# A state-space kernel on eight cores: one written place for every word of its prefix blocks, the next convolution behind the last sums, and products taken out of their steps

## The chip, the cores and the metric

The kernel runs on 8 cores of one Trainium2 chip. Its time is that of the slowest core, in device microseconds (us). Each run is compared with runs of the kernel before on the same chip.

## The reference, cut to what matters

Two layers, each `x + s * g`, with g a SiLU of a gated or low-rank network. The kernel spends most of its time in the first part of s of layer 0, a Mamba block over B = 2 sequences of 2048 tokens:

```python
xz = x @ in_proj_w
xi, z = jnp.split(xz, 2, axis=-1)
xc = lax.conv_general_dilated(xi.transpose(0, 2, 1), conv_w, window_strides=(1,), padding=[(D_CONV - 1, 0)], ...)
xc = _silu(xc + conv_b[None, :, None]).transpose(0, 2, 1)
x_dbl = xc @ x_proj_w
dt, Bm, Cm = jnp.split(x_dbl, [DT_RANK, DT_RANK + D_STATE], axis=-1)
dt = jax.nn.softplus(dt @ dt_proj_w + dt_proj_b)
def step(h, inp):
    dt_t, B_t, C_t, x_t = inp
    dA = jnp.exp(dt_t[..., None] * A)
    h = dA * h + dt_t[..., None] * B_t[:, None, :] * x_t[..., None]
    y = jnp.sum(h * C_t[:, None, :], axis=-1)
    return (h, y)
```

The state h (512 channels by 16 states) runs through the whole sequence.

## The kernel before, in words

Each core owns 256 tokens of both sequences, and computes the state at their start by itself, from all tokens ahead of them (up to 1792 a sequence, laid in reverse, with zeros where there are none). These make eight prefix blocks of 448 tokens, k = 0 to 7, four for each sequence. For each block the state's share is a sum over tokens of exp(A * later) * dt * x * B, with `later` the running sum of dt. It has 32 steps: step s is block s // 32, state n = (s % 32) // 2 and half h = s % 2 of the channels. I write 3.26 for step 26 of block 3 (state 13, half 0).

What a step takes:
- a product, `pwb` = `pdrive` (dt * x, two groups of 128 channels by 448 tokens) times the row of B of that state. For 12 of the 16 states GpSimd makes it (`pool_wb`, L788), with a row that SP's DMA has spread to all partitions (L705). For the other 4, the wide rows, TensorE spreads the row into a PSUM bank (`pe_row`, L721) and VectorE multiplies (L1010). `wide_of` says which. One PSUM bank holds the wide row, so the next one waits for both products of the last.
- two decays on ScalarE, exp(A * later) into one of three PSUM banks (`act_decay`, L879). A decay waits until the bank three decays back has been used.
- two multiply-and-accumulate instructions on VectorE, `dve_state` (L1019), each followed by a read of the accumulator.
- `pwb` is a ring of 8 steps: a product waits until the step 8 earlier is done.

Beside the steps of block b the engines make what later blocks need, in words. A word is a name and the block that it is for; the number at its end is a group g of 128 channels.
- Tokens of block b+2 (normalised by GpSimd, `xhat`, L770; transposed by TensorE, `xT`; scaled by ScalarE, `u`; zeroed at sequence ends by GpSimd, `real`, L779).
- Convolution of block b+2: TensorE `half0..3` (input product, L902), ScalarE `xi0..3` (copy out of PSUM, L814), TensorE `conv0..3` (four taps into the same bank, L909). The SiLUs `xc0..3` (L838) come with a change of ScalarE's table ahead and behind, in the next block. `half g` waits for a PSUM bank: group 0 and 1 for VectorE's `w0` and `w1` of block b+1, the others for `w2`, `w3`. `xi g` waits for `half g`; `conv g` waits for `xi g`.
- Chain of block b+1: TensorE `xp`, `dt0..3` (L919); ScalarE `dt`, `exp`, `one`, `ln`, `cor` (a softplus in five words a group, L848 to L868); VectorE `relu0..3` (L986); TensorE `sum0..3` (four pieces of two instructions each, L928, which waits for `cor`, `ln` and `relu`); VectorE `later0..3` (a small copy at L995 and a scan that reads the sum, L996) and `w0..3` (dt * x into `pdrive`, L1001). GpSimd's products of the next block wait for `w1` (h = 0) and `w3` (h = 1).
- `low` in block 3: four small instructions of VectorE (L963 to L970), once.

Each engine works its instructions off in order. The order is made in `placed` and `pe_placed`: each word has a place, a number counted in steps of the block ahead of its own; step s has place s, and the sort puts a word ahead of the step of the same place. Before, the place is that of one list (`BEFORE_ACT`, `BEFORE_PE`, `BEFORE_DVE`, `BEFORE_POOL`) plus an offset for early blocks (`LATE_TOKENS`, `LATE_CONV`, `LATE_CHAIN`, `SILU_AT`, `PLACED_AT`), by `place_of`. VectorE's two products stand right ahead of the first of their two steps (L1007 to L1010). Behind the last step the core's own 256 tokens follow (about 600 us on); some of its words already stand among the steps of block 7.

## Time and profile before

| what | us |
|---|---|
| median of 3 runs of the kernel before | 856.85 |
| the three runs | 856.13, 856.85, 864.53 |
| the profiled execution, its own time | 854.75 |
| span of the slowest core (core 1) in it | 852.9 |
| spans of the 8 cores | 847.4 to 852.9 |
| busy in the span: VectorE, TensorE, ScalarE, GpSimd | 697.4, 627.7, 616.4, 588.4 |

The span runs from the core's first instruction to its last. The profiled execution took 1.85 us more than the span of its slowest core. In the profile PE is TensorE (PEld its weight loads), DVE is VectorE, ACT is ScalarE, POOL is GpSimd, SP is the engine that issues the DMAs. First starts of the blocks' steps on VectorE: 83.4, 153.9, 214.0, 282.4, 347.9, 412.8, 475.2 and 533.6 us; the last step ends at 600.0.

### The profile page before, as it was taken

To read this page: it belongs to the slowest core of one execution; us is meant where nothing else is said; L and a number is where in the kernel's file an instruction comes from. 1 tells how busy PE (TensorE), PEld (TensorE's weight loads), DVE (VectorE), ACT (ScalarE), POOL (GpSimd) and SP (SyncE) were. 2 spreads that over 40 slices of the span, in tenths; PEclk is the share of its full clock that TensorE was granted. 3 is DMA by queue.
4 is the path that set the end of the run, shared out by engine and by line. 5 is a ranking of instruction groups with operands and counts; after the bars stand their busy time and mean duration, and the time that the engine had idled before them with its cause. 6 is when DMAs were issued, how large, how long until landed. Compare 5 with 4: busy or idle time off the path is not lost. (4 is left out here: it accounts for less than half of the span.)

```text
span 852.9 us, 8836 instructions; the slowest of 8 cores (847.4 to 852.9 us)
## 1 busy us (share of the span) xinstructions
PE 627.7 (74%) x1903; PEld 341.5 (40%) x1903; DVE 697.4 (82%) x1656; ACT 616.4 (72%) x1194; POOL 588.4 (69%) x427
## 2 busy tenths in 40 slices
...
DMA packets 42905, 50.03 MB, mean 59 GB/s; under 512 B 10391, under 2 KB 37459, under 8 KB 42852
## 3 DMA queue, kind: packets, MB, share of 16 engines
...
## 5 line engine op out<-in xcount | busy, mean ns | idle before, releaser
L788 POOL TENSOR_TENSOR pwb<-pdrive,pbrow 128x896 f32<-128x896 f32 x192 | 395.5, 2088 | 98.1 <-DVE pwb L1019 56.0
L879 ACT ACTIVATE y_ps<-plater,aneg 128x448 f32<-128x448 f32 x342 | 207.0, 624 | 65.6 <-DVE pwb L1019 59.9
L1019 DVE SCALAR_TENSOR_TENSOR pwb<-y_ps,pwb 128x448 f32<-128x448 f32 x342 | 203.2, 619 | 36.6 <-ACT y_ps L879 33.3
L879 ACT ACTIVATE unit<-plater,aneg 128x448 f32<-128x448 f32 x170 | 106.0, 624 | 21.8 <-DVE pwb L1019 21.8
L1019 DVE SCALAR_TENSOR_TENSOR pwb<-unit,pwb 128x448 f32<-128x448 f32 x170 | 105.3, 620 | 20.1 <-ACT unit L879 18.7
L1628 POOL TENSOR_TENSOR drive<-wx,rows 128x1024 f32<-128x1024 f32 x32 | 75.4, 2356 | 37.8 <-DVE unit L1861 28.5
L1861 DVE TENSOR_TENSOR_SCAN unit<-unit,drive 128x512 f32<-128x512 f32 x64 | 76.1, 1217 | 10.7 <-ACT unit L1355 7.2
L909 PE MATMUL bank<-pxi,pdiag 128*128 128x448 f32 x192 | 79.9, 562 | 0.0
L721 PE MATMUL unit<-pxp,ident 16*128 16x448 f32 x64 | 38.0, 677 | 53.1 <-DVE pwb L1010 53.1
L1010 DVE TENSOR_TENSOR pwb<-pdrive,unit 128x896 f32<-128x896 f32 x64 | 66.5, 1080 | 0.0
L902 PE MATMUL bank<-pu,w_in 128*128 128x452 f32 x96 | 48.7, 641 | 19.0 <-DVE pdrive L1001 15.0
L1107 PE MATMUL y_ps<-ident,hc 128*128 128x128 f32 x256 | 41.1, 317 | 22.1 <-DVE hc L1869 22.1
L1355 ACT ACTIVATE unit<-dt,aneg 128x256 f32<-128x256 f32 x128 | 55.0, 470 | 1.9 <-DVE carry L2450 1.1
L909 PEld LDWEIGHTS bank<-pxi,pdiag 128*128 128x128 f32 x192 | 37.9, 199 | 40.5 <-issue 40.1
L928 PE MATMUL bank<-psoft,ident 128*128 128x448 f32 x96 | 49.3, 599 | 0.0
L1107 PEld LDWEIGHTS y_ps<-ident,hc 128*128 128x128 f32 x256 | 35.0, 164 | 29.5 <-DVE hc L1869 26.4
L1869 DVE TENSOR_TENSOR hc<-unit,rows 128x512 f32<-128x512 f32 x64 | 42.0, 680 | 0.7
L721 PEld LDWEIGHTS unit<-pxp,ident 16*128 16x128 f32 x64 | 10.8, 209 | 77.9 <-issue 76.9
L928 PE MATMUL bank<-pdrive,ident 128*128 128x448 f32 x48 | 28.2, 675 | 12.0 <-ACT psoft L864 12.0
L902 PEld LDWEIGHTS bank<-pu,w_in 128*128 128x128 f32 x96 | 19.9, 217 | 42.7 <-DVE pdrive L1001 18.7
L919 PE MATMUL bank<-pxp,w_dt 16*128 16x448 f32 x48 | 29.0, 726 | 10.7 <-DVE pxp L978 10.4
L1362 ACT ACTIVATE carry<-unit 128x4 f32<-128x4 f32 x61 | 9.8, 168 | 35.6 <-DVE hc L1869 35.4
...
## 6 DMA issues: line engine op xcount, KB each, us to landing
...
lora_scale<-in_L_ffn_scales_dram SPq DMA_DIRECT2D x2, 768.0 KB, 13.5
...
```

The costliest lines, as they stand in the source:

```text
L721: nc.tensor.matmul(pwide[:, 0:BLK], ident[0:NS, n:n + 1].to_broadcast([NS, P]), pxp[k % 2][0:NS, :], start=True, stop=True).then_inc(b_pe, 1)
L788: nc.gpsimd.tensor_tensor(dst, w, row, ALU.mult).then_inc(b_wb_pool, 1)
L879: nc.scalar.activation(pdecay[q % NDEC][:, 0:BLK], plater[k % 2][:, g, 0:BLK], ACT.Exp, scale=aneg[:, g, n:n + 1]).then_inc(b_decay, 1)
L902: last = t.matmul(pbank[f"conv{g}", k][:, 0:BLKX], w_in[:, j, g * P:(g + 1) * P], pu[:, j, :], start=(j == 0), stop=(j == KD - 1))
L909: last = t.matmul(pbank[name, k][:, 0:BLK], pdiag[:, g, tap, :], pxi[:, g, NTAP - 1 - tap:NTAP - 1 - tap + BLK], start=(tap == 0), stop=(t ...
L928: last = t.matmul(pbank[f"dt{g}", k][:, 0:BLK], one[:, :], part, start=(n == 0), stop=(n == 3))
L1010: v.tensor_tensor(*wb_operands(both), ALU.mult).then_inc(b_wb_dve, 1)
L1019: v.scalar_tensor_tensor(pwb[s % NWB][:, j, :], pdecay[(2 * s + j) % NDEC][:, 0:BLK], 1.0, pwb[s % NWB][:, j, :], ALU.mult, ALU.mult, accu ...
L1107: last = t.matmul(y_ps[j][:, g * P:(g + 1) * P], hc[n % NPROD][:, g * B + j, :], ident[:, :], start=False, stop=(n == NS - 1), is_transpos ...
L1355: last = a_.activation(u[:, k * TOK:(k + 1) * TOK], dt[p][:, g, :], ACT.Exp, scale=aneg[:, g, n:n + 1])
L1628: g_.tensor_tensor(drive[n % 2][:, :, :].rearrange("p (g b) t -> p g b t", b=B), wx[p][:, :, :].rearrange("p g (b t) -> p g b t", b=B), ro ...
L1861: v.tensor_tensor_scan(u[:, :], u[:, :], d, 0.0, ALU.mult, ALU.add).then_inc(S["scan_done"], 1)
```

## The change

All offsets and `place_of` go. Each word has a row with its own place for blocks 1 to 7. Which four states are wide rows stands in `WIDE`, the place of their TensorE word in `WIDE_AT`, and the places of VectorE's products in `PROD_AT`; a product is now a word, no longer part of a step. No instruction is added or left out; what changes is the order on each engine, and which of VectorE and GpSimd multiplies for some states. In the tables below some rows are left out:

```diff
-BEFORE_ACT = [("u", -25), ("xi0", -14.5), ("near", -12), ("xi1", -11.5), ("xi2", -7.5), ("xi3", -5.5),
-              ("xc0", 2), ("xc1", 2), ("xc2", 2), ("xc3", 2), ("dt0", 8), ("exp0", 8), ("one0", 9), ("dt1", 10), ("ln0", 10),
-              ("exp1", 11), ("cor0", 11), ("one1", 12), ("dt2", 13), ("ln1", 13), ("exp2", 14), ("cor1", 14),
-              ("one2", 15), ("dt3", 16), ("ln2", 16), ("exp3", 17), ("cor2", 17), ("one3", 18), ("ln3", 19),
-              ("cor3", 19), ("set", 24)]
 POOL_ONCE = [(27, ("small", 2))]
 DVE_ONCE = [(2, ("stats", 4)), (7, ("stats", 5)), (13, ("stats", 6)), (19, ("stats", 7))]
-BEFORE_POOL = [("xhat0", -37), ("xhat1", -36), ("xhat2", -35), ("xhat3", -34), ("real", -17)]
-BEFORE_PE = [("xT", -26), ("half0", -17), ("half1", -14), ("conv0", -13.5), ("half2", -10.3),
-             ("conv1", -10), ("half3", -8.3), ("conv2", -6.5), ("conv3", -4), ("xp", 5), ("dt0", 7),
-             ("dt1", 7), ("dt2", 7), ("dt3", 7), ("sum0", 12), ("sum1", 15), ("sum2", 19), ("sum3", 20)]
-BEFORE_DVE = [("xp", 6), ("relu0", 9), ("relu1", 11), ("relu2", 14), ("later0", 14), ("w0", 14), ("relu3", 17),
-              ("later1", 17), ("w1", 17), ("later2", 21), ("w2", 21), ("later3", 23), ("w3", 23), ("low", 26)]
-
-LATE_TOKENS = {2: 10, 3: 7, 4: 5, 5: 3, 6: 1}
-LATE_CONV = {2: 8.5, 3: 7, 4: 5, 5: 3, 6: 1}
-LATE_CHAIN = {1: 10, 2: 7, 3: 5, 4: 3, 5: 1}
 
 ROWS_AT = {1: NS - 2}
 
-PLACED_AT = {("half0", 1): -18, ("half1", 1): -17.5, ("half2", 1): -16.5, ("half3", 1): -16, ("conv0", 1): -12,
-             ("conv1", 1): -11, ("conv2", 1): -10, ("xi0", 1): 1.5, ("xi1", 1): 2.5, ("xi2", 1): 4, ("xi3", 1): 4.5}
-
-SILU_AT = {1: 12, 2: 8, 3: 6, 4: 4, 5: 2, 6: 2, 7: 2}
+
+ACT_AT = {
...
+    "xi0": (1.5, -6, -7.5, -9.5, -11.5, -11.5, -14.5),
...
+    "xi1": (2.5, -3, -4.5, -6.5, -8.5, -8.5, -11.5),
+    "xi2": (4, 1, -0.5, -2.5, -4.5, -4.5, -7.5),
+    "xi3": (5.5, 3, 1.5, -0.5, -2.5, -2.5, -5.5),
+    "xc0": (12.5, 9, 7, 5, 3, 3, 3),
...
+    "exp0": (18, 15, 13, 11, 9.5, 8.5, 8.5),
...
+    "ln1": (22, 20, 18.75, 16.75, 14.75, 13.75, 13.75),
+    "exp2": (22.8, 21, 19, 17, 15, 14, 14),
+    "cor1": (22.8, 21, 19, 17, 15, 14, 14),
...
+    "ln2": (24.4, 24, 22, 20, 18, 17, 17),
+    "exp3": (25.2, 24, 22, 20, 18, 17, 17),
+    "cor2": (25.2, 24.02, 22.02, 20.02, 18.02, 17.02, 17.02),
...
+    "ln3": (26.8, 26, 24, 23, 19.5, 19, 19),
+    "cor3": (26.82, 26.02, 24.02, 23.02, 20, 19.02, 19.02),
...
+}
+
+PE_AT = {
...
+    "half0": (-18, -8.4, -9.9, -11.9, -13.9, -13.9, -16.9),
+    "half1": (-17.5, -5.5, -7, -9, -11, -11, -13),
+    "conv0": (-12, -3.3, -4.8, -6.8, -8.8, -8.8, -7.8),
+    "half2": (-16.5, -1.8, -3.3, -5.3, -7.3, -7.3, -10.3),
+    "conv1": (-11, -1.5, -3, -5, -7, -7, -10),
+    "half3": (-16, 0.2, -1.3, -3.3, -5.3, -5.3, -10.28),
+    "conv2": (-14, 2, 0.5, -1.5, -3.5, -3.5, -6.5),
+    "conv3": (-4, 4.5, 3, 1, -1, -3, -3),
...
+    "sum0": (21.2, 19, 15, 15, 13, 12, 12),
+    "sum1": (23.6, 22, 20, 18, 16.5, 15, 15),
+    "sum2": (26.8, 26, 24, 22, 20, 19, 19),
+    "sum3": (27.6, 27, 25, 23, 21, 20, 20),
+}
+
+DVE_AT = {
...
+    "relu2": (22.8, 22, 20, 18, 16, 15.5, 15),
+    "later0": (22.8, 21, 19, 17, 15, 14, 14),
+    "w0": (22.82, 21.02, 19.02, 17.02, 15.02, 14.02, 14.02),
+    "relu3": (25.2, 24, 22, 20, 18, 17, 17),
+    "later1": (24.45, 23.25, 21.25, 19.25, 16.5, 16.25, 16.25),
+    "w1": (25.2, 24, 22, 20, 18, 17, 17),
+    "later2": (28.4, 28, 26, 23, 22, 21, 21),
+    "w2": (28.42, 28.25, 26.25, 24.25, 22.25, 21.25, 21.25),
+    "later3": (30, 30, 28, 26, 24, 23, 23),
+    "w3": (30.02, 30.02, 28.02, 26.02, 24.02, 23.5, 23.5),
+    "low": (32.4, 33, 31, 30, 27, 26, 26),
+}
+
+POOL_AT = {
...
+    "real": (-13, -4.5, -7, -9, -11, -11, -14),
+}
+
+WIDE = (
+    (2, 6, 10, 14),
+    (0, 4, 8, 12),
+    (3, 7, 12, 15),
+    (2, 6, 10, 14),
+    (1, 4, 10, 13),
+    (1, 5, 9, 13),
+    (1, 5, 9, 13),
+    (2, 5, 9, 13),
+)
+
+WIDE_AT = (
+    (-17, -7.5, 14, 22),
+    (-3.4, 2, 10, 18),
+    (1, 8, 18, 24),
+    (-2, 6, 13, 22),
+    (-4, 2, 14, 20),
+    (-4, 4, 12, 20.75),
+    (-4, 4, 12, 20),
+    (-2, 4, 8, 20),
+)
+
+PROD_AT = (
+    (4, 4, 12, 12, 20, 20, 26.5, 26.5),
+    (0, 0, 8, 8, 16, 16, 24, 24),
+    (6, 6, 14, 14, 24, 24, 30, 30),
+    (4, 4, 12, 12, 20, 20, 28, 28),
+    (2, 2, 8, 8, 19, 20, 26, 26),
+    (2, 2, 10, 10, 18, 18, 26, 26),
+    (2, 2, 10, 10, 18, 18, 26, 26),
+    (4, 4, 10, 10, 18, 18, 26, 26),
+)
+
...
+            return WIDE[k]
...
-            todo = [*once] + [(place_of(k, name, place), (name, k)) for k in range(1, NBLK) for name, place in front
-                              if (name, k) not in done]
+            todo = [((k - 1) * NSTEP + row[k - 1], (name, k)) for k in range(1, NBLK) for name, row in front.items()
+                    if (name, k) not in done] + [*once]
             todo += [(s, ("step", s)) for s in range(NBLK * NSTEP)]
...
-        WIDE_FIRST = {(wide_of(0)[0], 0): -17, (wide_of(0)[1], 0): -7.5, (wide_of(1)[0], 1): NSTEP - 3.4}
+        PRODUCTS = [(k * NSTEP + PROD_AT[k][NPAIR * j + h], ("product", k * NSTEP + NPAIR * n + h))
+                    for k in range(NBLK) for j, n in enumerate(wide_of(k)) for h in range(NPAIR)]
         pe_placed = sorted(
-            [(place_of(k, name, place), (name, k)) for k in range(1, NBLK) for name, place in BEFORE_PE
+            [((k - 1) * NSTEP + row[k - 1], (name, k)) for k in range(1, NBLK) for name, row in PE_AT.items()
              if (name, k) not in SET_UP_PE]
-            + [(k * NSTEP + NPAIR * n - 6, (f"wide{n}", k)) for k in range(NBLK) for n in wide_of(k)
-               if (n, k) not in WIDE_FIRST]
-            + [(place, (f"wide{n}", k)) for (n, k), place in WIDE_FIRST.items()],
+            + [(k * NSTEP + WIDE_AT[k][j], (f"wide{n}", k)) for k in range(NBLK) for j, n in enumerate(wide_of(k))],
             key=lambda t: t[0])
...
-            m = k * NWIDE + n // ROW_EVERY
+            m = k * NWIDE + wide_of(k).index(n)
...
+            if name == "product":
+                wait_wb(dve, k)
+                v.tensor_tensor(*wb_operands(k), ALU.mult).then_inc(b_wb_dve, 1)
+                return
...
             v = nc.vector
             k, n, h = s // NSTEP, s % NSTEP // NPAIR, s % NPAIR
-            if on_dve(s) and h == 0:
-                for both in range(s, s + NPAIR):
-                    wait_wb(dve, both)
-                    v.tensor_tensor(*wb_operands(both), ALU.mult).then_inc(b_wb_dve, 1)
             if on_dve(s):
                 dve.wait_ge(b_wb_dve, dve_done(s))
```

What the places come to, by engine, at the ends of blocks (`:k` is the word's block, P a product of VectorE):

```
end of block 2
 TensorE before  half1:4 conv0:4 sum2:3 wide15:2 sum3:3 half2:4 conv1:4 half3:4 wide2:3 conv2:4 conv3:4
 TensorE after   half1:4 sum2:3 wide15:2 sum3:3 conv0:4 half2:4 conv1:4 half3:4 wide2:3 conv2:4 conv3:4
 VectorE before  relu3:3 later1:3 w1:3 P2.22 P2.23 2.22 2.23 2.24 2.25 later2:3 w2:3 2.26 2.27 later3:3 w3:3 2.28
 VectorE after   later1:3 relu3:3 w1:3 2.22 2.23 P2.24 P2.25 2.24 2.25 later2:3 2.26 w2:3 2.27 later3:3 2.28 w3:3
end of block 4
 TensorE before  half0:6 half1:6 conv0:6 sum2:5 wide13:4 sum3:5 half2:6 conv1:6 half3:6 conv2:6 wide1:5 conv3:6
 TensorE after   half0:6 sum2:5 wide13:4 sum3:5 half1:6 conv0:6 half2:6 conv1:6 half3:6 wide1:5 conv2:6 conv3:6
 VectorE before  4.17 relu3:5 later1:5 w1:5 P4.18 P4.19 4.18 4.19 4.20 4.21 later2:5 w2:5 4.22 4.23 later3:5 w3:5
 VectorE after   later1:5 4.17 relu3:5 w1:5 4.18 P4.20 4.19 P4.21 4.20 4.21 later2:5 4.22 w2:5 4.23 later3:5 4.24 w3:5
 ScalarE before  4.21 xi1:6 4.22 4.23 4.24 4.25 xi2:6 4.26 4.27 xi3:6 4.28
 ScalarE after   4.22 4.23 xi1:6 4.24 4.25 4.26 4.27 xi2:6 4.28 4.29 xi3:6 4.30
end of block 5
 TensorE before  half1:7 conv0:7 sum2:6 sum3:6 wide13:5 half2:7 conv1:7 half3:7 conv2:7 conv3:7
 TensorE after   sum2:6 half1:7 sum3:6 wide13:5 half2:7 half3:7 conv1:7 conv0:7 conv2:7 wide1:6 conv3:7
```

The ends of blocks 0, 1 and 3 have TensorE's order of block 2's end (`half1`, `sum2`, `sum3`, `conv0`, `half2`, `conv1`, `half3`). In block 3, `low` stands behind step 29 instead of 28. In block 4, P4.08 and P4.09 stand ahead of step 8, where P4.10 and P4.11 stood ahead of step 10.

## Rows read from the trace of the kernel before

**Rows 1.** Windows, core 1: window, length, busy us (instructions) by engine, granted clock.
```profile
core 1: us, PE busy (x) PEld busy (x) DVE busy (x) ACT busy (x) POOL busy (x), PEclk, DMA share, GB/s
214.00:282.40 68.40, 55.06 (x121) 23.29 (x120) 53.85 (x153) 54.64 (x101) 56.91 (x35) 0.83 0.19 52
...
475.20:533.50 58.30, 30.72 (x56) 11.26 (x56) 52.65 (x154) 50.81 (x91) 49.28 (x25) 0.72 0.19 53
...
sum 516.00, PE 370.17 PEld 159.19 DVE 439.67 ACT 428.93 POOL 424.16; mean PE 46.27 PEld 19.90 DVE 54.96 ACT 53.62 POOL 53.02
```

**Rows 2.** Waits of VectorE, 83 to 600 us: total, times, longest.
```profile
DVE pwb L1019 <- ACT y_ps L879: 33.3, 27, 3.0
DVE pwb L1019 <- ACT unit L879: 18.7, 22, 2.9
DVE plater L995 <- PE bank L928: 11.6, 8, 3.9
DVE pwb L1019 <- POOL pwb L788: 4.0, 5, 1.3
DVE plater L995 <- PE unit L928: 3.4, 2, 3.2
```

**Rows 3.** Timeline of VectorE at the ends of blocks 2 and 5: start, duration.
```profile
259.42 2.08 DVE L1010 TENSOR_TENSOR pwb<-pdrive,unit 128x896 f32<-128x896 f32 x2
...
265.70 0.62 DVE L1019 SCALAR_TENSOR_TENSOR pwb<-y_ps,pwb 128x448 f32<-128x448 f32 x1 [0.22 <-ACT y_ps L879]
...
266.25 0.62 DVE L1019 SCALAR_TENSOR_TENSOR pwb<-unit,pwb 128x448 f32<-128x448 f32 x1
...
270.07 0.15 DVE L995 COPY plater<-plater 128x1 f32<-128x1 f32 x1 [3.19 <-PE unit L928]
...
271.20 0.60 DVE L1001 TENSOR_TENSOR pdrive<-unit,pxc 128x448 f32<-128x448 f32 x1
...
457.71 0.15 DVE L995 COPY plater<-plater 128x1 f32<-128x1 f32 x1 [3.24 <-PE bank L928]
```

**Rows 4.** Timeline of TensorE at the ends of blocks 2 and 4.
```profile
259.56 3.38 PE L902 MATMUL bank<-pu,w_in 128*128 128x452 f32 x4 [3.56 <-DVE pdrive L1001]
262.73 4.30 PE L909 MATMUL bank<-pxi,pdiag 128*128 128x448 f32 x8
266.87 0.92 PE L928 MATMUL unit<-pdrive,ident 128*128 128x448 f32 x2
...
275.54 3.17 PE L909 MATMUL bank<-pxi,pdiag 128*128 128x448 f32 x8
278.54 1.68 PE L902 MATMUL bank<-pu,w_in 128*128 128x452 f32 x4
...
385.07 3.38 PE L902 MATMUL bank<-pu,w_in 128*128 128x452 f32 x4 [3.46 <-DVE pdrive L1001]
```

**Rows 5.** Timeline of ScalarE: the copy `xi3`, blocks 0, 1, 2, 3, 5.
```profile
156.23 0.53 ACT L814 ACTIVATE pxi<-bank 128x452 f32<-128x452 f32 x1
...
215.50 0.53 ACT L814 ACTIVATE pxi<-unit 128x452 f32<-128x452 f32 x1
...
281.27 0.53 ACT L814 ACTIVATE pxi<-bank 128x452 f32<-128x452 f32 x1
...
342.38 0.53 ACT L814 ACTIVATE pxi<-bank 128x452 f32<-128x452 f32 x1
...
467.90 0.55 ACT L814 ACTIVATE pxi<-unit 128x452 f32<-128x452 f32 x1 [0.77 <-PE unit L902]
```

**Rows 6.** Timeline of TensorE: the word `half3`, blocks 0, 1 and 3.
```profile
153.53 1.68 PE L902 MATMUL bank<-pu,w_in 128*128 128x452 f32 x4
...
213.48 1.68 PE L902 MATMUL unit<-pu,w_in 128*128 128x452 f32 x4
...
339.78 1.68 PE L902 MATMUL bank<-pu,w_in 128*128 128x452 f32 x4
```

**Rows 7.** Timeline: GpSimd's product behind `w3`; VectorE's last instruction of `low`.
```profile
211.77 2.10 POOL L788 TENSOR_TENSOR pwb<-pdrive,pbrow 128x896 f32<-128x896 f32 x1 [7.62 <-DVE pdrive L1001]
...
343.26 1.48 DVE L970 TENSOR_SCALAR far<-far 128x4 f32<-128x4 f32 x1
```

32 lines of the change are left out of this document (10 added, 22 removed), and 27 rows, old and new, of tables (ACT_AT, DVE_AT, PE_AT, POOL_AT).

## The prediction

> **What bounds the kernel now.** I read the windows of the eight prefix blocks (0 to 7), then VectorE's waits over them, then the timelines of VectorE, TensorE and ScalarE at the end of a block. The stretch from 83 to 600 us holds 517 of the 852.9 us. In it three engines are nearly level: VectorE is busy 439.7 us, ScalarE 428.9 and GpSimd 424.2, with TensorE at 370.2 [rows 1]. None is full. Block 6, whose steps have no convolution beside them, takes 58.3 us; block 2, with nearly the same busy time of VectorE (53.9 against 52.7), takes 68.4 [rows 1]. So what can be gained is waits, up to ten us a block.
>
> VectorE's waits say which [rows 2]. ScalarE ends 52.0 us of them (33.3 + 18.7): three decay banks let it lead by one and a half steps only, so its own work (the softplus words, the four SiLUs) shows through. TensorE's sums end another 15.0 us (11.6 + 3.4, ten times, the longest 3.9): VectorE reaches `later`, the scan that reads the sum, and the sum isn't there. GpSimd ends 4.0 us.
>
> The end of block 2 shows why. VectorE idles 3.19 us, until 270.07, and then scans [rows 3]. TensorE had waited for a bank until 259.56 and ran block 4's `half1` (3.38 us) and `conv0` (4.30 us); only then, at 266.87, came the first piece of block 3's `sum2` [rows 4]. `conv0` is read by a SiLU in the next block, `sum2` at once.
>
> **TensorE's order: conv0 behind sum2 and sum3** (in the ends of blocks 0 to 4; in block 5 still later). The same words stand in the queue, nothing is added. In the row above `sum2` can start 4.3 us earlier, where VectorE's wait was 3.2. Over the stretch this frees at most the 15.0 us of rows 2. But TensorE's queue from `half1` to `half3` runs without a gap and holds the same words in either order: `half3` ends where it did, at 278.54 + 1.68 = 280.22 [rows 4], and behind it comes ScalarE's copy `xi3`, now at 281.27, 1.05 us later [rows 5]. ScalarE works in order: what VectorE gains beyond this slack, `xi3` gives back, since ScalarE waits there for `half3` with the steps' decays queued behind it. So the end of a block gains the slack of `xi3`, plus what `half1` starts earlier, plus what new places of `xi3`, of `half3`, or of work of VectorE beside them let through. The slacks (copy's start less half's end) [rows 5, 6]: block 0, 156.23 - 155.21 = 1.02; block 1, 215.50 - 215.16 = 0.34; block 2, 1.05; block 3, 342.38 - 341.46 = 0.92; block 5 none: the copy at 467.90 has ScalarE waiting 0.77 for the half.
>
> I went through each of the six word by word, from the times of before, with a step of VectorE at 1.10 us (two rows of 0.62, 0.55 from start to start), a scan with its copy at 1.1 (270.07 to 271.20), the `w` behind it at 0.5 to 0.6, a product at 1.0 [rows 3], a sum or a convolution at 3.17 and a half at 1.68 [rows 4].
> - Block 0: `later1` stands ahead of `relu3`, and `half3` ends about 0.3 sooner. 1.02 + 0.3 = 1.3.
> - Block 1: slack 0.34, and `cor3` stands behind one more step, which delays `sum3`. GpSimd idles 7.62 us for `w3` here [rows 7] and VectorE then waits for its products (part of the 4.0 of rows 2); `w3` is put behind one more step (1.1 us), which uses up what the sum's wait had cost. 0.2.
> - Block 2: `sum3` then ends at 270.9, `half3` 0.3 later than before. 1.05 - 0.3 = 0.75. Most of the 3.19 comes back at `xi3`.
> - Block 3: slack 0.92, less 0.27 for a later start of the convolutions: 0.65 on ScalarE. But `low`, some 2.3 us that only VectorE does (its last instruction takes 1.48 [rows 7]), moves from behind step 28 to behind step 29, just where ScalarE stands at `xi3`. VectorE works in that hole and ScalarE catches up: 2.4.
> - Block 4: `half1` goes behind the sums too, and `xi2`, `xi3` two steps later. TensorE is free at 385.07 - 3.46 = 381.6 [rows 4]; `sum2` waits for `cor2`, 384.0 to 387.2; `wide13` for P21, done at 388.8; `sum3` ends at 393.0, `half1` 394.7, `conv0` 397.8, `half2` 399.5, `conv1` 402.7, `half3` 404.4, before ScalarE comes to its copy. The wait of 3.9 us (the longest of rows 2) goes whole. The row `relu3`, `later1`, `w1` and two products (4.2 us with no step in it, against ScalarE's lead of 1.65) is broken up by steps, which gives 1.5 more. 5.4; less 0.9 for words at the lower clock: 4.5.
> - Block 5: `sum2` ahead of `half1`, `half3` ahead of `conv1` and `conv0`. `sum2` ends at 450.1, `half1` 451.8, `sum3` 455.8 (it waits for `cor3`), `half2` 458.5; `half3` waits for `w3` at 460.6 and ends at 462.3, 5.6 sooner than the 467.9 of [rows 5]. The wait of 3.24 goes [rows 3] and 0.4 of the softplus words: 3.6. What is late next is `conv3`, at 475.9, against the last SiLU, which I put at 476.8.
>
> Sum: 1.3 + 0.2 + 0.75 + 2.4 + 4.5 + 3.6 = 12.75.
>
> **The softplus words.** A step is drawn ahead of `ln1`, of `exp3`, of `cor2`; `later0` and `later1` go ahead of `relu2` and `relu3`, `w0` behind a step. No instruction is added. ScalarE runs almost without a gap here, so swapping its words moves VectorE's waits more than it shrinks them: -0.5 to +0.5 a block. I take 0.3, in block 6 alone, which has no convolution. `later0` is asked for one word earlier and may wait up to 0.8 for `sum0`; ScalarE's wait that stood there covers it, and without it that would be 0.8 a block.
>
> **Wide rows and products.** Blocks 2, 4 and 7 move one or two of their four rows. It stays at 8 products a block on VectorE, 1.0 each [rows 3], and 24 of 2.10 on GpSimd [rows 7]. In block 4 the pair P8, P9 now falls where VectorE waits for ScalarE: 0.5. GpSimd makes the products of steps 10, 11, 18 and 19 instead; it has 9 to 12 us of idle time a block (68.4 - 56.9, 58.3 - 49.3 [rows 1]), mostly for want of a free buffer: cost 0; without that cover 2.1 for each. `real`, two steps later on GpSimd, is a short word; only in block 0 it holds up `half0` and with it `xi0`, by 1.0, and the wait at `xi3` behind it hides that. `conv2` of block 1 ahead of `conv0` costs nothing, as the SiLUs that read both come behind all four.
>
> In all 12.75 + 0.3 + 0.5 = 13.55. I take 13, since not all of them will add. SP's loads, the first 83 us and the own chunk behind 600 us keep their order and move with the steps. The profiled execution took 854.75 us (span 852.9): 854.75 - 13 = 841.75. The median of the runs lies 2.1 above it: 843.9, forecast 844.
>
> **TensorE's clock** is the price that I can't fix. The granted clock is 0.83 in block 2 and 0.72 in block 6 [rows 1]: it alternates between 1.2 and 2.4 GHz. Behind 3.56 us of idle time `half1` took 3.38 us, elsewhere 1.68; `conv0` behind it took 4.30, another 3.17 [rows 4]. In block 4 the new order leaves TensorE idle twice (381.6 to 384.0, 387.2 to 388.8) with a sum behind each. Bounds by these rows: 0 to 1.7 for a half, 0 to 3.2 for a sum or convolution, in each of the six ends. I take 0.9, in block 4 alone, nearest to the 1.1 that `conv0` paid. The Trainium skill (TensorE: Matmul & The Clock Gate, Part 1) says that the throttled state is the default and that activity releases it; by that rule each new idle stretch would put the sums at the lower clock, where now it is `half1` and part of `conv0`. The rows agree in sign.
>
> **Rivals.**
> 1. Given back whole: the queue from `half1` to `half3` binds everywhere and only the slacks stay, 1.0 + 0.3 + 1.05 + 0.9 + 1.0 + 0 = 4.3. For it: a queue without a gap [rows 4] and no slack in block 5. Against it: in blocks 4 and 5 `xi3` or `half3` really changes place. 856.85 - 4.3 = 852.5. With its like (from 8.6 faster to 8.6 slower) 0.25.
> 2. All 15.0 us stay, and the softplus words bring 0.7 a block besides: 15 + 5 = 20, so 837. For it: VectorE is busy only 439.7 of 517. Against it: the slacks. 0.1.
> 3. Slower: the lower clock falls on the queue from `half1` to `half3` in each block. That is 17.7 us at the full clock; 7 us of it at half speed end `half3` 3.5 later, 2.5 beyond a slack of 1.0. Six ends: +15, so 872. It decides from 1 us of lateness on. It is what the rule named above would do if the new idle stretches drew the clock down each time. Against it: TensorE's idle time at a block's end stays nearly the same in sum. 0.05.
> The forecast (8.6 to 17 us gained) has 0.6.
>
> So faster by over 1%, under 848.3 (about what a measurement of this kernel can tell from no change): 0.7; within 1%: 0.25; slower: 0.05. The range is 837 to 853, from the second rival's time to the first's.
>
> **What would show it.** VectorE's wait for sums should fall from 15.0 us to under 4. `sum2` and `sum3` should stand right behind `half1` at the ends of blocks 0 to 3, `conv0` behind them. ScalarE should wait 1 to 3 us for `half3` ahead of `xi3` there, and hardly in 4 and 5. The time from a block's first step to the next's should fall most in blocks 4 and 5 (64.9 and 62.4 us now, about 60 and 59 then) and not in block 1. TensorE's busy time should stay within 10 us of 370. It is wrong if the waits for sums vanish and the end of the stretch moves by less than 8; if ScalarE's waits grow among the softplus words; or if a block's granted clock falls well below 0.8.

## The result, and the profile after

The changed kernel took 837.52 us (median of 4 runs, 835.64 to 838.73), the kernel before beside it 860.69 (4 runs, 856.13 to 865.09). The ratio is 0.9729, 95% interval 0.9659 to 0.98: faster. The forecast was 844 in a range of 837 to 853. The runs of before fall into two groups, near 856 and near 865, of which only one of the first was profiled (the last section shows a part behind the prefix blocks that has two lengths), so I compare profiled executions block by block. By these the gain is 854.75 - 838.67 = 16.1 us, where the prediction had 13.

Block lengths, from a block's first step on VectorE to the next block's, median of the 8 cores, us (the last column is the stretch from step 0.00 to the end of step 7.31; its median is taken by itself, and the blocks' medians don't add up to it, because a block's longer form, of which the last section speaks, falls on different cores in different blocks):

| kernel | 0 | 1 | 2 | 3 | 4 | 5 | 6 | 7 | stretch |
|---|---|---|---|---|---|---|---|---|---|
| before | 69.8 | 60.0 | 68.3 | 65.5 | 64.8 | 62.4 | 58.4 | 66.5 | 514.9 |
| after | 67.9 | 60.0 | 64.7 | 62.7 | 59.2 | 58.2 | 57.9 | 64.9 | 497.8 |
| gain | 1.9 | 0.0 | 3.6 | 2.8 | 5.6 | 4.2 | 0.5 | 1.6 | 17.1 |
| forecast | 1.3 | 0.2 | 0.75 | 2.4 | 5.0 | 3.6 | 0.3 | 0 | 13.55 |

The longest stretch of any core went from 516.6 (core 1) to 500.5 (core 2), 16.1 us as in the totals. Ahead of the stretch the cores take 80 to 84 us in both kernels, behind it 252 to 254 before and 250 to 256 after. The windows of core 1, the core of [rows 1], after the change, for block 2, block 6 and the sum over all eight:

```profile
core 1: us, PE busy (x) PEld busy (x) DVE busy (x) ACT busy (x) POOL busy (x), PEclk, DMA share, GB/s
...
212.40:277.10 64.70, 53.00 (x124) 22.67 (x123) 53.39 (x154) 54.88 (x101) 57.44 (x36) 0.87 0.26 55
...
457.20:515.10 57.90, 35.07 (x67) 13.72 (x66) 52.85 (x156) 50.96 (x91) 50.90 (x26) 0.74 0.24 53
...
sum 495.60, PE 364.10 PEld 158.14 DVE 440.10 ACT 429.68 POOL 425.07; mean PE 45.51 PEld 19.77 DVE 55.01 ACT 53.71 POOL 53.13
```

VectorE, ScalarE and GpSimd are busy for the same times as in [rows 1], within 1 us. So the gain is waits. TensorE is busy 6 us less with the same work, and block 2's granted clock is 0.87 where it was 0.83: that is the first sign of what the prediction missed.

Waits of VectorE on the slowest core (5), 83 to 590 us: total, times, longest. They answer to [rows 2].

```profile
DVE pwb L1093 <- ACT y_ps L953: 37.1, 38, 2.9
DVE pwb L1093 <- ACT unit L953: 12.1, 15, 2.9
DVE pwb L1093 <- POOL pwb L862: 3.3, 4, 1.0
DVE pxp L1056 <- PE unit L990: 2.8, 1, 2.8
...
DVE plater L1073 <- PE bank L1002: 2.1, 2, 1.4
```

The 15.0 us of waits for sums on core 1 are 2.1 on this core and 1.4 on core 1. The fourth row is one wait of 2.8 us for `xp`, on some cores (see the last section); before, core 1 waited 0.5 for it.

The end of block 2 on TensorE, core 1, against [rows 4]: `half1`, the first piece of `sum2`, the wide row, the first piece of `sum3`, `conv0`, `half2`, `conv1`, `half3`.

```profile
257.88 1.78 PE L976 MATMUL bank<-pu,w_in 128*128 128x452 f32 x4 [2.23 <-DVE pdrive L1079]
259.50 0.91 PE L1002 MATMUL unit<-pdrive,ident 128*128 128x448 f32 x2
...
262.60 1.01 PE L795 MATMUL unit<-pxp,ident 16*128 16x448 f32 x2
263.55 1.02 PE L1002 MATMUL bank<-pdrive,ident 128*128 128x448 f32 x2
...
266.66 3.17 PE L983 MATMUL bank<-pxi,pdiag 128*128 128x448 f32 x8
269.66 1.68 PE L976 MATMUL unit<-pu,w_in 128*128 128x452 f32 x4
271.18 3.17 PE L983 MATMUL bank<-pxi,pdiag 128*128 128x448 f32 x8
274.19 1.68 PE L976 MATMUL bank<-pu,w_in 128*128 128x452 f32 x4
```

Each sum is four such pieces. The order is as forecast, and the queue still runs without a gap. But `half1` took 1.78 us and not 3.38, and `conv0` 3.17 and not 4.30. From `half1` to the end of `half3` it is 275.87 - 257.88 = 18.0 us, before 280.22 - 259.56 = 20.7 [rows 4]. I had taken that length as fixed. The idle time ahead of `half1` was 2.23 us instead of 3.56.

ScalarE and VectorE then still wait a little, as forecast; the copy `xi3` and step 3.00:

```profile
275.90 0.55 ACT L888 ACTIVATE pxi<-bank 128x452 f32<-128x452 f32 x1 [0.91 <-PE bank L976]
```

```profile
277.08 0.62 DVE L1093 SCALAR_TENSOR_TENSOR pwb<-y_ps,pwb 128x448 f32<-128x448 f32 x1 [1.12 <-ACT y_ps L953]
```

### The profile page after: what moved, and what is told of

It reads as the page before. It is cut to its first block and busy times, and to the rows that moved or that the text cites. A ratio compares the mean times of both kernels' runs of the same rounds, so it can differ in the third digit from the quotient of the medians.

```text
span 836.9 us, 8836 instructions; the slowest of 8 cores (829.3 to 836.9 us)
## 1 busy us (share of the span) xinstructions
PE 624.1 (75%) x1903; PEld 341.7 (41%) x1903; DVE 698.2 (83%) x1656; ACT 617.7 (74%) x1194; POOL 588.1 (70%) x427
## 5 line engine op out<-in xcount | busy, mean ns | idle before, releaser
L1093 DVE SCALAR_TENSOR_TENSOR pwb<-unit,pwb 128x448 f32<-128x448 f32 x170 | 105.1, 618 | 13.1 <-ACT unit L953 12.1
L983 PE MATMUL bank<-pxi,pdiag 128*128 128x448 f32 x192 | 75.5, 540 | 0.0
L1036 DVE TENSOR_TENSOR pwb<-pdrive,unit 128x896 f32<-128x896 f32 x64 | 66.6, 1080 | 0.0
L795 PE MATMUL unit<-pxp,ident 16*128 16x448 f32 x64 | 36.1, 647 | 34.4 <-DVE pwb L1036 34.4
L1002 PE MATMUL bank<-psoft,ident 128*128 128x448 f32 x96 | 52.1, 629 | 0.0
L983 PEld LDWEIGHTS bank<-pxi,pdiag 128*128 128x128 f32 x192 | 36.0, 189 | 37.1 <-issue 36.7
L976 PE MATMUL bank<-pu,w_in 128*128 128x452 f32 x96 | 44.1, 589 | 8.5 <-DVE pdrive L1079 5.4
L993 PE MATMUL bank<-pxp,w_dt 16*128 16x448 f32 x48 | 34.1, 841 | 16.3 <-DVE pxp L1056 12.6
L795 PEld LDWEIGHTS unit<-pxp,ident 16*128 16x128 f32 x64 | 10.2, 197 | 57.7 <-issue 56.4
L1002 PEld LDWEIGHTS bank<-psoft,ident 128*128 128x128 f32 x96 | 21.6, 225 | 23.3 <-issue 23.3
## 6 DMA issues: line engine op xcount, KB each, us to landing
lora_scale<-in_L_ffn_scales_dram SPq DMA_DIRECT2D x2, 768.0 KB, 12.1
```

The costliest lines, as they stand in the source:

```text
L795: nc.tensor.matmul(pwide[:, 0:BLK], ident[0:NS, n:n + 1].to_broadcast([NS, P]), pxp[k % 2][0:NS, :], start=True, stop=True).then_inc(b_pe, 1)
L983: last = t.matmul(pbank[name, k][:, 0:BLK], pdiag[:, g, tap, :], pxi[:, g, NTAP - 1 - tap:NTAP - 1 - tap + BLK], start=(tap == 0), stop=(t ...
L1002: last = t.matmul(pbank[f"dt{g}", k][:, 0:BLK], one[:, :], part, start=(n == 0), stop=(n == 3))
L1036: v.tensor_tensor(*wb_operands(k), ALU.mult).then_inc(b_wb_dve, 1)
L1093: v.scalar_tensor_tensor(pwb[s % NWB][:, j, :], pdecay[(2 * s + j) % NDEC][:, 0:BLK], 1.0, pwb[s % NWB][:, j, :], ALU.mult, ALU.mult, accu ...
```

## The experiments

All are read by block lengths, in the table's units. Totals stand beside them with the ratio to the kernel before and its interval where there is one, but in the profiled executions the part behind the stretch takes anything from 250 to 266 us, so the totals rank the kernels only roughly.

| kernel | 0 | 1 | 2 | 3 | 4 | 5 | 6 | 7 | stretch |
|---|---|---|---|---|---|---|---|---|---|
| `pe_order_alone` | 67.9 | 61.1 | 65.7 | 63.4 | 64.2 | 59.0 | 58.6 | 66.5 | 505.2 |
| `pe_order_undone` | 80.0 | 62.3 | 66.3 | 66.6 | 65.5 | 60.4 | 57.4 | 64.9 | 523.7 |
| `wide_undone` | 69.0 | 60.9 | 65.8 | 62.9 | 59.9 | 59.2 | 58.1 | 66.5 | 502.4 |
| `half0_twice` | 72.5 | 61.6 | 65.3 | 63.8 | 63.5 | 61.2 | 57.9 | 66.5 | 511.3 |
| `words_undone` | 68.0 | 61.6 | 65.5 | 63.8 | 60.7 | 59.0 | 57.7 | 65.4 | 502.9 |
| `xi_block4_back` | 68.0 | 60.6 | 64.8 | 62.8 | 62.6 | 59.8 | 58.1 | 64.9 | 501.8 |
| `xi_later` | 68.0 | 59.1 | 64.5 | 63.7 | 62.0 | 58.2 | 57.7 | 64.9 | 497.9 |
| `half3_back` | 68.1 | 60.2 | 64.8 | 62.7 | 59.2 | 60.5 | 57.5 | 64.9 | 498.6 |
| `half3_first` | 68.5 | 62.6 | 64.4 | 63.4 | 59.2 | 58.2 | 57.9 | 64.9 | 501.0 |
| `half3_first_twice` | 70.0 | 60.8 | 64.7 | 63.4 | 59.1 | 58.2 | 57.9 | 64.9 | 499.4 |
| `pairs_wide7_back` | 68.9 | 60.9 | 65.8 | 62.9 | 59.2 | 58.2 | 57.9 | 66.5 | 500.4 |
| `low_back` | 67.9 | 60.2 | 64.7 | 61.7 | 59.0 | 58.3 | 57.9 | 64.9 | 494.9 |

**TensorE's order alone**: the kernel before with the new places of TensorE's words (its wide rows keep their old ones). The old offsets are written as rows here, and two of the changed rows are shown.

```diff
-    "conv0": (-12, -5.0, -6.5, -8.5, -10.5, -12.5, -13.5),
+    "conv0": (-12, -3.3, -4.8, -6.8, -8.8, -8.8, -7.8),
...
-    "half3": (-16, 0.2, -1.3, -3.3, -5.3, -7.3, -8.3),
+    "half3": (-16, 0.2, -1.3, -3.3, -5.3, -5.3, -10.28),
```

> The kernel before with TensorE's new order of halves, convolutions and sums alone; ScalarE, VectorE, GpSimd, wide rows and products as before. Theory 1 (TensorE's order carries the gain, and the queue that no longer idles before half1 keeps the full clock): VectorE's wait for sums falls from 15.0 us to under 5, blocks 2, 4 and 5 shorten by 2 to 4 us each, and 9 to 14 of the 16 us measured in the profile are there. What is missing is missing in blocks 2 and 4, where xi2 and xi3 come back to their old places and ScalarE waits for half3. Theory 2 (the softplus words of ScalarE and VectorE carry it): at most 5 us of gain, since xi3 gives back what the sums free.

Measured 853.39 us (ratio 0.9903, 0.9872 to 0.9933). The stretch gains 9.7 of the 17.1 us, in blocks 0 (1.9), 2 (2.6), 3 (2.1) and 5 (3.4), but in block 4 only 0.6, and block 1 is 1.1 longer. VectorE's waits for decays, core 1:

```profile
DVE pwb L1093 <- ACT y_ps L953: 41.6, 32, 3.0
DVE pwb L1093 <- ACT unit L953: 19.5, 24, 2.9
```

There is no wait for sums on this core any more, and those for ScalarE's decays are 61.1 us, where they were 52.0 [rows 2]. In the median of the 8 cores the first went from 14.7 to 0.6, the second from 52.3 to 61.5 (and to 50.3 in the kernel after). So the order frees the 15 us, 9 of them come back as waits for ScalarE, and the other edits take those away. The end of block 2 shows the clock too: `half1` and the first piece of `sum2`, core 1.

```profile
257.07 2.30 PE L976 MATMUL bank<-pu,w_in 128*128 128x452 f32 x4 [2.64 <-DVE pdrive L1079]
259.16 1.70 PE L1002 MATMUL unit<-pdrive,ident 128*128 128x448 f32 x2
```

Here the lower clock still falls on part of `half1` and on two pieces of `sum2`. From `half1` to the end of `half3` it is 19.7 us, between the 20.7 of before and the 18.0 of after.

**TensorE's order undone**: the kernel after with the old places of TensorE's words.

```diff
-    "conv0": (-12, -3.3, -4.8, -6.8, -8.8, -8.8, -7.8),
+    "conv0": (-12, -5.0, -6.5, -8.5, -10.5, -12.5, -13.5),
...
-    "sum1": (23.6, 22, 20, 18, 16.5, 15, 15),
+    "sum1": (23.6, 22, 20, 18, 16, 15, 15),
```

> The kernel after with TensorE's old places of xT, half, conv, xp, dt and sum; all else as after. Theory 1: the waits for sums return (over 12 us) and the time is within 4 us of the kernel before (over 850 where the kernel before has 856 to 860). Theory 2: half or more of the gain stays, under 848.

Measured 872.73 us (1.0102, 1.0084 to 1.0119), slower than before. The stretch loses 25.9 us, 12.1 in block 0 alone. VectorE's waits for sums there, core 1:

```profile
DVE plater L1073 <- PE bank L1002: 24.2, 10, 8.5
...
DVE plater L1073 <- PE unit L1002: 4.1, 3, 3.2
```

So undoing one part doesn't measure its share: the other words have moved around the new order (28.3 us of waits for sums, where before had 15.0). The same caution holds for `wide_undone` and `words_undone`.

**Wide rows and products undone**: `WIDE`, `WIDE_AT` and the products' places of before.

```diff
-    (4, 4, 12, 12, 20, 20, 26.5, 26.5),
+    (4, 4, 12, 12, 20, 20, 28, 28),
...
-    (2, 2, 8, 8, 19, 20, 26, 26),
+    (2, 2, 10, 10, 18, 18, 26, 26),
...
-    (4, 4, 10, 10, 18, 18, 26, 26),
+    (2, 2, 10, 10, 18, 18, 26, 26),
```

> The kernel after with the old wide rows, their old TensorE places, and each pair of products again right ahead of its first step. My forecast had 0.5 us for it, and block 4's broken row of products 1.5 us besides: 2 us slower than after, in block 4, and nothing elsewhere. Theory 2b: block 7 (66.5 before, 64.9 after), which I had down for nothing, goes back to 66.5, and block 2 (68.4 to 64.7) loses part of its gain, 4 us or more in all.

Measured 852.44 us (0.9865, 0.9845 to 0.9884). The stretch loses 4.6: blocks 0, 1, 2 and 5 about 1 each, block 4 0.7 (expected 2), block 7 1.6 (forecast 0), as the second theory had it. A step in block 7 shows part of it: VectorE waits for step 7.09's decay (first row; `wide_undone`, core 1) 3.01 us, in the kernel after (second fence, core 1) 1.89.

```profile
536.33 0.62 DVE L1093 SCALAR_TENSOR_TENSOR pwb<-y_ps,pwb 128x448 f32<-128x448 f32 x1 [3.01 <-ACT y_ps L953]
```

```profile
529.77 0.62 DVE L1093 SCALAR_TENSOR_TENSOR pwb<-y_ps,pwb 128x448 f32<-128x448 f32 x1 [1.89 <-ACT y_ps L953]
```

**Half0 twice**: the kernel before, in which `half0` of blocks 2 to 7 is computed twice into the same bank. Nothing is left out and no order is changed; TensorE does more, just ahead of its idle time.

```diff
-                for j in range(KD):
+                for again in range(2 if g == 0 and k >= 2 else 1):
+                    for j in range(KD):
```

> The kernel before, where half0 of blocks 2 to 7 is computed twice into the same bank (the same values): 1.5 us of work more on TensorE, in the idle stretch ahead of half1. If the clock is what made half1 and conv0 slow (3.38 and 4.30 us at block 2's end, 1.68 and 3.17 at the full clock), they run at the full clock now, half1 to half3 takes 18 us instead of 20.7, and blocks 2 and 4 are 2 to 3 us shorter although TensorE does more: 3 to 8 us faster in all. If the clock plays no part, the time is the same or up to 3 us longer.

Measured 859.72 us (0.9944, 0.9908 to 0.9981). With 24 matrix instructions more it isn't slower, as the theory of the clock had it. Block 0, where TensorE was busiest (61.0 of 70.5 us before, core 1), loses 2.7 and block 1 1.6; but blocks 2, 3, 4 and 5 gain 3.0, 1.7, 1.3 and 1.2. The end of block 2 on TensorE, core 1: `half0` twice, `half1`, `conv0`, `half3`.

```profile
255.94 3.20 PE L903 MATMUL bank<-pu,w_in 128*128 128x452 f32 x8
261.08 1.78 PE L903 MATMUL bank<-pu,w_in 128*128 128x452 f32 x4 [1.95 <-DVE pdrive L1002]
262.70 3.17 PE L910 MATMUL bank<-pxi,pdiag 128*128 128x448 f32 x8
...
277.39 1.68 PE L903 MATMUL bank<-pu,w_in 128*128 128x452 f32 x4
```

The idle time ahead of `half1` is 1.95 us instead of 3.56 [rows 4], `half1` and `conv0` take 1.6 and 1.1 us less, and `half3` ends 18.0 us after `half1`'s start instead of 20.7: the same 18.0 as in the kernel after, with the old order. That `half1` and `conv0` met the lower clock was thus worth 2.7 us of block 2.

**Softplus words undone**: the places of before for ScalarE's `dt` to `cor` and VectorE's `relu`, `later`, `w`.

```diff
-    "ln3": (26.8, 26, 24, 23, 19.5, 19, 19),
+    "ln3": (26.8, 26, 24, 22, 20, 19, 19),
...
-    "later1": (24.45, 23.25, 21.25, 19.25, 16.5, 16.25, 16.25),
+    "later1": (25.2, 24, 22, 20, 18, 17, 17),
```

> The kernel after with the old places of ScalarE's dt, exp, one, ln, cor and of VectorE's relu, later, w; TensorE's order, the copies, wide rows and products as after. My forecast gave these words -0.5 to +0.5 us a block: the prefix stretch (497.8 us by the median core in the kernel after) stays within 3 us. Theory 2, that they carry a real part: the stretch grows by 6 us or more, 1 us a block or more in blocks 1 to 6.

Measured 852.82 us (0.9886, 0.9827 to 0.9946). The stretch loses 5.1: 1.6, 0.8, 1.1, 1.5 and 0.8 in blocks 1 to 5, 0.5 in block 7, and nothing in block 6, the only one in which I had seen a gain. That lies between the two theories, the first with at most 3 us and the second with 6 or more. VectorE's waits for decays, core 1, in `words_undone` (first fence) and in the kernel after (second):

```profile
DVE pwb L1093 <- ACT y_ps L953: 37.4, 31, 2.9
DVE pwb L1093 <- ACT unit L953: 18.8, 21, 2.9
```

```profile
DVE pwb L1093 <- ACT y_ps L953: 38.4, 39, 2.9
DVE pwb L1093 <- ACT unit L953: 12.1, 15, 2.9
```

56.2 against 50.5 us; in the median of the cores 58.5 against 50.3. Where the waits stand, block 3 of `words_undone` shows. VectorE's rows of words (`relu`, `later` and `w` with no step between them) stand ahead of steps 3.17 and 3.20, and two steps behind each, at 3.19 and 3.22, VectorE waits for ScalarE (core 1).

```profile
313.23 0.62 DVE L1093 SCALAR_TENSOR_TENSOR pwb<-unit,pwb 128x448 f32<-128x448 f32 x1 [0.69 <-ACT unit L953]
...
321.33 0.62 DVE L1093 SCALAR_TENSOR_TENSOR pwb<-unit,pwb 128x448 f32<-128x448 f32 x1 [0.63 <-ACT unit L953]
```

In the kernel after both waits are gone and the one ahead of step 3.16 is 0.46 instead of 0.93. `later0`, asked for sooner, costs 0.67 back: its scan waits.

```profile
308.30 1.08 DVE L1074 TENSOR_TENSOR_SCAN plater<-pones,bank 128x448 f32<-128x448 f32 x1 [0.67 <-issue]
```

So the loss comes behind rows of words with no step between them. ScalarE's and VectorE's words weren't undone apart.

**The copies xi of block 4's end at their old places**, `near` with them:

```diff
-    "xi1": (2.5, -3, -4.5, -6.5, -8.5, -8.5, -11.5),
-    "xi2": (4, 1, -0.5, -2.5, -4.5, -4.5, -7.5),
-    "xi3": (5.5, 3, 1.5, -0.5, -2.5, -2.5, -5.5),
+    "xi1": (2.5, -3, -4.5, -6.5, -8.5, -10.5, -11.5),
+    "xi2": (4, 1, -0.5, -2.5, -4.5, -6.5, -7.5),
+    "xi3": (5.5, 3, 1.5, -0.5, -2.5, -4.5, -5.5),
```

> The kernel after with the four copies xi0 to xi3 of block 4's end two steps earlier, where they stood before. If xi is what gives the freed time back, ScalarE stands 2 to 4 us before half3 there and block 4 (59.2 us) grows by 2 to 4, to 61 to 63, and no other block changes by more than 0.5. If the giving back is no matter of xi, block 4 stays at 59.2 (or 61.9, which some cores show already).

Measured 854.03 us (0.9882, 0.9834 to 0.993). Block 4 loses 3.4 (two cores 6.0), as expected; but block 5 also loses 1.6 and block 1 0.6, which I had not expected. ScalarE waits there 4.87 us ahead of `xi1`, core 1:

```profile
385.56 0.55 ACT L888 ACTIVATE pxi<-bank 128x452 f32<-128x452 f32 x1 [4.87 <-PE bank L976]
```

The order of TensorE alone gives block 4 only 0.6, and without the copies' new places 3.4 of its 5.6 us are lost: there the two edits belong together. Which copy waits I had wrong: it is `xi1`, since `half1` stands behind both sums, and not `xi3`.

**The copies xi2, xi3 two steps later in blocks 0 to 3**, to see whether ScalarE's waits there still cost:

```diff
-    "xi3": (5.5, 3, 1.5, -0.5, -2.5, -2.5, -5.5),
+    "xi3": (5.5, 5, 3.5, 1.5, -0.5, -2.5, -5.5),
```

> The kernel after with the copies xi2 and xi3 two steps later at the ends of blocks 0 to 3 too, as they stand in block 4. ScalarE waits 12.5 us for halves ahead of these copies in the kernel after. If they are what limits, blocks 1, 2 and 3 shorten by 1 to 2.5 us each and the time falls by 3 to 6 us below the kernel after. If GpSimd (which waits for w3) or the convolutions behind xi3 bind instead, the stretch stays at 497.8 or grows, by up to 2 us a block where conv3 comes too late for the SiLU.

Measured 847.41 us (0.9836, 0.9762 to 0.991). Blocks 1 and 2 gain 0.9 and 0.2, block 3 loses 1.0, block 4 loses 2.8, and the stretch doesn't move (497.9). ScalarE's waits for halves fell from 14.1 to 6.8 us on core 1 all the same. Block 4's 2.8 is its longer form, on seven cores instead of three. The one core with both blocks 1 and 4 short took 496.0, the three such cores of the kernel after 495.4 to 495.7. So the theory that these waits are what is left to gain is wrong.

**Half3 of block 5's end behind conv1 again**:

```diff
-    "conv0": (-12, -3.3, -4.8, -6.8, -8.8, -8.8, -7.8),
+    "conv0": (-12, -3.3, -4.8, -6.8, -8.8, -8.8, -10.29),
...
-    "half3": (-16, 0.2, -1.3, -3.3, -5.3, -5.3, -10.28),
+    "half3": (-16, 0.2, -1.3, -3.3, -5.3, -5.3, -8.3),
```

> The kernel after with TensorE's half3 at the end of block 5 behind conv0 and conv1 instead of ahead of them. By my forecast half3 then ends some 6 us later and ScalarE's xi3 stands for it: block 5 grows from 58.2 by 1.5 to 3.5 us, of which VectorE's products hide some. If the place of half3 is of no account, under 0.5.

Measured 850.06 us (2 runs, no interval). Block 5 loses 2.3, as ScalarE waits for the half (core 1):

```profile
452.12 0.55 ACT L888 ACTIVATE pxi<-unit 128x452 f32<-128x452 f32 x1 [3.84 <-PE unit L976]
```

**Half3 ahead of conv1 in blocks 0 to 3 too**, a try at a version faster than the kernel after:

```diff
-    "half3": (-16, 0.2, -1.3, -3.3, -5.3, -5.3, -10.28),
+    "half3": (-16, -1.6, -3.1, -5.1, -7.1, -5.3, -10.28),
```

> The kernel after with the last half of a convolution, half3, ahead of conv1 at the ends of blocks 0 to 3 (four places of TensorE, nothing else). In the kernel after ScalarE still waits there for half3 ahead of its copy xi3, 0.9 to 1.8 us each, and VectorE's first steps behind it wait 1.1 to 3.3 us. w3, for which half3 waits, is done 0.5 us or more before conv1 starts, so half3 can end about 2.9 us sooner and conv1, which nobody reads for several steps, later. Theory (what still binds a block's end is the queue of TensorE from half1 to half3, so an end gains what ScalarE's wait at xi3 shows): those four waits go from about 5 us in sum to under 1, and blocks 0 to 3 get shorter by 0.8 to 1.5 us each, 3 to 5 us in all, stretch 493 to 495 against 497.8. Rival (ScalarE's waits there are only where its lead is spent, and its decays or GpSimd's products are late next): the waits at xi3 go, but the waits of VectorE move to the steps behind and the stretch stays within 1 us of 497.8.

Measured 850.73 us (0.981, 0.9711 to 0.9908). The theory is wrong, and the rival is right that the waits move; but the stretch is 3.2 longer (501.0), where the rival had it within 1. In block 1's end the wait at `xi3` is gone, and VectorE then waits at steps 2.02, 2.03 and 2.04 for GpSimd (`half3_first`, core 1):

```profile
215.84 0.62 DVE L1093 SCALAR_TENSOR_TENSOR pwb<-y_ps,pwb 128x448 f32<-128x448 f32 x1 [0.86 <-POOL pwb L862]
...
218.43 0.62 DVE L1093 SCALAR_TENSOR_TENSOR pwb<-unit,pwb 128x448 f32<-128x448 f32 x1 [1.42 <-POOL pwb L862]
...
220.47 0.62 DVE L1093 SCALAR_TENSOR_TENSOR pwb<-y_ps,pwb 128x448 f32<-128x448 f32 x1 [0.86 <-POOL pwb L862]
```

In the kernel after (core 1) it waited 2.23 us for ScalarE at 2.02 and 0.87 for GpSimd at 2.04, 3.10 in all where `half3_first` has 3.14; both wait another 0.87 at 2.05:

```profile
216.90 0.62 DVE L1093 SCALAR_TENSOR_TENSOR pwb<-y_ps,pwb 128x448 f32<-128x448 f32 x1 [2.23 <-ACT y_ps L953]
...
220.16 0.63 DVE L1093 SCALAR_TENSOR_TENSOR pwb<-y_ps,pwb 128x448 f32<-128x448 f32 x1 [0.87 <-POOL pwb L862]
```

GpSimd had been idle 7.82 us for `w3` and started the first of these products behind it:

```profile
210.79 2.09 POOL L862 TENSOR_TENSOR pwb<-pdrive,pbrow 128x896 f32<-128x896 f32 x1 [7.82 <-DVE pdrive L1079]
```

So next behind ScalarE's wait stands GpSimd's late start, within 1 us. On the best core the stretch is 495.1 (after 495.4); the median is worse because six cores, not two, show the long form of block 1.

**The same with half0 twice**: the loop of `half0_twice` added to it.

```diff
+    "half3": (-16, -1.6, -3.1, -5.1, -7.1, -5.3, -10.28),
...
+                for again in range(2 if g == 0 and k >= 2 else 1):
```

> The same with half0 of blocks 2 to 7 computed twice (the four instructions once more into the same bank, so 1.7 to 3.4 us more of TensorE a block and the same result). In the kernel before this alone shortened blocks 2, 3 and 4, because half1 and conv0 then ran at the full clock; in the kernel after the words at the lower clock near a block's end are fewer: half1 of block 3 by 0.7 us, sum2 of blocks 2, 5, 6 and 7 by 1.0 to 1.8. Theory (the clock's gain is already had with the new order): no block gets shorter by more than 0.5 us than in half3_first, and block 0 or 1 gets longer by 1 to 3, as in the kernel before; total equal or some us longer. Rival (the clock still costs at the ends of blocks): blocks 1 and 4 keep their short length on all eight cores, where in the kernel after some cores show 2.7 us more, and the slowest core is 2 to 3 us faster.

Measured 852.52 us (0.9881, 0.9811 to 0.995). Block 2 doesn't gain any more (64.7 against 64.4), so there the clock's gain is already in the new order. Against `half3_first` block 0 loses 1.5, as the theory had it, and block 1 gains 1.8, which it hadn't: the longer form of block 1 (62.6) is on no core. The median stretch is 499.4 against 501.0, the longest of any core 506.0 against 502.6. Blocks 1 and 4 don't stay short on all cores, as the rival wanted.

**Pairs of products, and block 7's wide rows, back**: `PROD_AT` of blocks 0 to 6 right ahead of the steps, with the wide rows of after; block 7 as before.

```diff
-    (4, 4, 12, 12, 20, 20, 26.5, 26.5),
+    (4, 4, 12, 12, 20, 20, 28, 28),
...
-    (2, 2, 8, 8, 19, 20, 26, 26),
+    (2, 2, 8, 8, 20, 20, 26, 26),
...
-    (4, 4, 10, 10, 18, 18, 26, 26),
+    (2, 2, 10, 10, 18, 18, 26, 26),
```

> The kernel after with VectorE's products in blocks 0 to 6 right ahead of their steps again, in pairs, but with the same wide rows as after (this changes one pair of block 0 and one product of block 4), and block 7 with the four wide rows, TensorE's places and products of before. Undoing all wide rows and products cost 4.6 us, in blocks 0, 1, 2, 4, 5 and 7. If products apart from their steps are worth something by themselves, blocks 0 and 4 get longer by 0.5 to 1 each. If it is the choice and place of wide rows, only block 7 gets longer, by 1.6. My prediction had 0.5 in block 4 from the pair that moved (state 5 to 4), which stays here, and nothing in 7. I expect block 0 within 0.5, block 4 within 0.5, block 7 back to 66.5.

Measured 857.87 us (2 runs, no interval, so the total ranks nothing), stretch 500.4. Block 7 loses its 1.6. Blocks 0, 1 and 2 lose 1.0, 0.9 and 1.1, the same as with all wide rows undone, and the only edit ahead of them is one pair of products in block 0, a step and a half later. That I hadn't expected. Blocks 4 and 5 lose nothing: 0.7 of block 4 was thus the other choice of rows (states 4 and 10 for 5 and 9) with their places on TensorE, and 1.0 of block 5, by elimination and not by a run of its own, `wide13` behind `sum3` rather than ahead of it.

**Low behind step 28 of block 3 again**:

```diff
-    "low": (32.4, 33, 31, 30, 27, 26, 26),
+    "low": (32.4, 33, 31, 29, 27, 26, 26),
```

> The kernel after with the four small instructions low of VectorE behind step 28 of block 3 again instead of behind step 29. My prediction gave 1.75 of block 3's 2.4 us to this move: 2.3 us of work that only VectorE does, now in the hole that ScalarE's wait at xi3 leaves. If that is right, block 3 gets longer by 1.5 to 2 us (62.7 to about 64.4) and VectorE's wait behind xi3, 3.3 us in the kernel after, grows by that much or another appears. If block 3's gain came from the full clock and the order of TensorE instead, it changes by less than 0.7.

Measured 843.28 us (one run). Block 3 gets *shorter*, 61.7 instead of 62.7, on all eight cores. The kernel after, VectorE, core 1: the first of the four instructions of `low`, and step 3.30 behind them.

```profile
334.34 1.41 DVE L1041 TENSOR_TENSOR b_two<-b_rows,b_two 6x256 fp32r<-6x256 f32 x1
...
337.64 0.61 DVE L1093 SCALAR_TENSOR_TENSOR pwb<-y_ps,pwb 128x448 f32<-128x448 f32 x1
```

And with `low` one step earlier, the first instruction of `low` and step 3.29:

```profile
329.47 0.41 DVE L1041 TENSOR_TENSOR b_two<-b_rows,b_two 6x256 fp32r<-6x256 f32 x1
...
331.77 0.61 DVE L1093 SCALAR_TENSOR_TENSOR pwb<-y_ps,pwb 128x448 f32<-128x448 f32 x1
```

The first instruction takes 1.41 us in one place and 0.41 in the other (in the kernel before also 0.41); the last section shows what GpSimd does then. ScalarE had step 3.30's first decay ready by 335.8, so `low` at 334.34 to 337.64 is on the path; one step earlier it lies in the same wait of ScalarE and is 1.0 us shorter.

## Why the prediction was right, and where it wasn't

- **What bounds the kernel, and where the gain comes from** was right: waits only; the waits for sums went (15.0 to 1.4 us on core 1), blocks 4 and 5 gained most and block 1 nothing. So was the thought that much of them is given back at ScalarE, as TensorE's order alone shows (15 freed, 9 back). Rivals 1 and 3 didn't come. The 16 us lie between the forecast's 13 and rival 2's 20, and rival 2's term for the softplus words, 5 us, is what undoing them cost.
- **The time itself**, 837.52 us, lies 6.5 below the forecast and at rival 2's 837, barely inside the range. About half of the 6.5 is the larger gain (838.67 for 841.75 in the profiled execution). The other half is that I put the median 2.1 above the profiled execution, and it came 1.15 below; nothing in the prediction foresaw that.
- **The step that failed: "`half3` ends where it did", with the clock priced as a loss alone.** I gave the end of block 2 0.75 us, it was 3.6. I had both levels in [rows 4] (3.38 and 1.68 us for one `half`) and put no chance on the high one. In the kernel after the idle time ahead of `half1` is 2.23 us and not 3.56, `half1` runs at the full clock, and `half3` ends 2.7 us sooner behind `half1`'s start. With TensorE's order alone (2.64 us of idle time) that is 1.0 us, so the rest needs the other words' places too. `half0_twice` gets 3.0 us in block 2 without any reordering. The Trainium skill (TensorE: Matmul & The Clock Gate, Part 1) says that activity releases the throttle; I used that rule for the new idle stretches only. The trace of `half0_twice` agrees with it: with one more `half0` and 1.95 us of idle time ahead of it instead of 3.56, `half1` took 1.78 us instead of 3.38.
- **Block 3: the right sum from wrong terms.** 1.75 of 2.4 us were to come from `low`; its move costs 1.0. TensorE's order alone gives 2.1 there, where I had 0.65, and undoing the softplus words takes 1.1. That this sum came out near is luck.
- **Block 4** (5.0 forecast, 5.6) **and block 5** (3.6, 4.2): right in mechanism, by `xi_block4_back` and `half3_back` (block 5's is 2.3 of the 4.2), though in block 4 the copy that matters is `xi1`. `sum2` did take more than at the full clock in block 4 (4.97 us from 375.17 to 380.14, instead of 3.17), the 0.9 that I had taken off; `half3` was ready long before its copy all the same.
- **The softplus words: mis-sized term**, 0.3 forecast, 5.1 by undoing them. I saw that rows of words without a step cost VectorE what ScalarE's lead doesn't cover, and counted it in block 4 alone (1.5, measured there); blocks 1, 2, 3 and 5 lose 0.8 to 1.6 each as well.
- **Wide rows and products: mis-sized term**, 0.5 forecast, 4.6 by undoing them; 1.6 in block 7, where I had nothing.
- The terms don't add: TensorE's order alone gives 9.7, undoing the other two loses 5.1 and 4.6, with 17.1 in all (sum 19.4), but undoing the order loses 25.9. Added to the order, all other edits together bring 17.1 - 9.7 = 7.4; so 5.1 and 4.6 are what a part is worth once the others stand around it, not shares of the gain.

What stays open: why one pair of products in block 0 decides 3 us over three blocks. In that kernel, as on the two cores of after with the long block 1, VectorE waited for `xp` of block 2 (1.12 and 2.77 us), but I can't say what starts it. Also not tried: the kernel after and `low_back` on one chip. By the stretch (494.9 against 497.8 in the median, 499.6 against 500.5 at the longest) `low_back` is the best version here; its one total of 843.28 us can't rank it.
